# The third step's split of x, moved on VectorE from behind y's low half to behind the second shuffle

## The diff under test

In stage t = 2 the call `x_lo(t + 1)` stood behind `gated` and `y_rest` and ahead of the shared expert's sums. It now stands where the stages from the fourth on have it: behind the second shuffle, ahead of `shared_product(f, 0)`, the product of up with silu(gate). The instructions and semaphores are the same; only their order on VectorE differs, in this one stage.

```diff
@@ -1574,7 +1574,7 @@
                     variance(a)
                 if t == 2:
                     swap(t, 1)
-                elif has(t + 1) and t != 1:
+                if has(t + 1) and t != 1:
                     x_lo(t + 1)
                 if t == PAIRS + 1:
                     last_products(f)
@@ -1618,8 +1618,6 @@
                     later_weights_lo()
                 if in_parts(a):
                     y_rest(a)
-                if t == 2:
-                    x_lo(t + 1)
                 if has(f):
                     shared_sum(f, 0)
                     if t == PAIRS:
```

## The program it belongs to

```python
q, k, v, g = x@w_q+b_q, x@w_k+b_k, x@w_v+b_v, x@w_g+b_g     # 8 heads of 32
q, k = theta_shift(q), theta_shift(k)                       # rotation by position
sim = einsum('bhnd,bhsd->bhns', q, k / scale) * decay_mask  # causal, no softmax
ret = group_norm(einsum('bhns,bhsd->bhnd', sim, v)) * gn_weight + gn_bias
x = layernorm(x + (silu(g) * ret) @ w_o + b_o)

expert, score = top1(x @ router_w.T), sigmoid(top logit)    # 8 experts, 512 hidden
routed = (up * silu(gate)) @ down_proj[expert]              # from score * x
shared = (silu(x @ shared_gate_w) * (x @ shared_up_w)) @ shared_down_w
out = layernorm(x + shared + routed)
```

## Baseline

| | before |
|---|---|
| time, median of 3 (lowest to highest) | 558.79 us (558.39 to 558.9) |
| the profiled execution, its own time | 558.9 us |
| its span in the profile | 557.1 us |
| TensorE matmuls, busy | 537.1 us (96%) |
| VectorE, busy | 414.3 us (74%) |
| ScalarE, busy | 229.6 us (41%) |
| GpSimd, busy | 337.7 us (61%) |
| mean granted TensorE clock | 0.987 |

### Its profile

The page is one execution under the profiler, slowest core; times in us unless marked ns, Lnnn a source line. Parts: engine busy times, 40 slices in busy tenths (PEclk is TensorE's granted clock), DMA queues, the critical chain, the costliest instruction groups (busy, mean ns, idle before and its releaser), DMA issues.

```text
span 557.1 us, 11796 instructions
## 1 busy us (share of the span) xinstructions
PE 537.1 (96%) x3830; PEld 453.8 (81%) x3830; DVE 414.3 (74%) x892; ACT 229.6 (41%) x410; POOL 337.7 (61%) x330
## 2 busy tenths in 40 slices
PE   8999995999999999999999889999999999999994
PEld 6777894789789789789788678888888888888884
DVE  5896988787987987987977778767866666666664
ACT  4435550355453353353354855133333333333331
POOL 1956674395495385785485385616786556566644
PEclk9999996999999999999999999999999999999998
DMA  8920503403623503603366713855586665565651
GB/s 267 318 94 3 188 3 111 153 2 50 238 94 63 204 1 51 216 1 117 113 251 243 289 53 118 277 181 188 189 195 202 198 189 177 175 198 194 198 181 38
DMA packets 46555, 83.82 MB, mean 150 GB/s; under 512 B 11361, under 2 KB 30577, under 8 KB 46481
## 3 DMA queue, kind: packets, MB, share of 16 engines
q1 hardware_dynamic: 38720, 64.52, 35.0%
q0 software_dynamic: 6112, 15.40, 10.4%
q10 hardware_dynamic: 1664, 3.15, 1.6%
HBM read 61.11 MB, written 22.34 MB: 150 GB/s over the span
## 4 chain that ended last, share of the span: by engine, by line
PE 81%; issue 6%; POOL 5%; DMA 3%; SPq 2%; DVE 2%; ACT 0%; POOLq 0%; DVEq 0%; ACTq 0%
PE duo L1740 46%; PE duo L2199 10%; PE duo L2030 4%; PE duo L1820 3%; PE duo L1845 3%; PE duo L2209 3%; PE duo L1902 3%; PE duo L2034 2%; POOL rstd L1014 2%; PE duo L2020 1%; DMA x_in<-x_t 1%; DMA rot<-rotation 1%; PE duo L2085 1%; PE duo L1934 1%; PE duo L2012 1%
## 5 line engine op out<-in xcount | busy, mean ns | idle before, releaser
L1740 PE MATMUL duo<-w_gu_hi,xsT 128*128 x320 | 107.2, 397 | 0.0
L1740 PE MATMUL duo<-x1T,wsgu 128*128 128x512 f32 x384 | 90.9, 393 | 0.7 <-DVE x1T L1241 0.7
L1740 PEld LDWEIGHTS duo<-x1T,wsgu 128*128 128x128 f32 x384 | 71.4, 188 | 15.9 <-DVE x1T L1241 1.2
L1151 POOL DMA_INDIRECT out_rows<-of,seat x39 | 39.6, 1014 | 56.5 <-DVE of L1697 54.2
L1740 PEld LDWEIGHTS duo<-w_gu_hi,xsT 128*128 128x128 f32 x320 | 59.7, 188 | 11.2
L1740 PE MATMUL duo<-w_gu,xsT 128*128 x160 | 62.0, 387 | 0.0
L1652 DVE SCALAR_TENSOR_TENSOR eh<-duo,seat,e_act 128x512 f32<-128x512 f32 x38 | 28.5, 751 | 40.1 <-PE duo L1740 40.1
L977 POOL TENSOR_TENSOR turned<-turned,swapped 128x1024 f32<-128x1024 f32 x16 | 38.6, 2410 | 30.8 <-DVE swapped L1215 30.8
L1224 DVE TENSOR_TENSOR sims<-duo,causal 128x512 f32<-128x512 f32 x64 | 41.0, 683 | 18.1 <-ACT sims L719 18.0
L719 ACT ACTIVATE sims<-duo 128x256 f32<-128x256 f32 x64 | 21.1, 382 | 74.3 <-PE duo L1820 74.0
L1142 POOL DMA_INDIRECT xz<-xz_d,seat x39 | 45.8, 1174 | 8.9 <-issue 8.7
(11 more groups left out here) (214 smaller groups left out, 1291.7 us busy)
## 6 DMA issues: line engine op xcount, KB each, us to landing
dn_rest<-dn_lo_d SPq DMA_DIRECT2D x39, 512.0 KB
w_gu<-L_ffn_gate_up_proj SPq DMA_DIRECT2D x8, 1024.0 KB, 9.0
x_in<-x_t SPq DMA_DIRECT2D x8, 512.0 KB, 5.4
x_res<-L_attn_x SPq DMA_DIRECT2D x8, 512.0 KB, 4.0
dn_raw<-L_ffn_down_proj SPq DMA_DIRECT2D x8, 512.0 KB, 7.6
dn_hi_d<-dn_top SPq DMA_DIRECT2D x8, 512.0 KB, 4.7
dn_lo_d<-dn_low SPq DMA_DIRECT2D x8, 512.0 KB, 5.4
xz_d<-zs SPq DMA_DIRECT2D x8, 512.0 KB, 4.3
```

The lines of the kernel that those rows point to most:

```text
L1151: pool.indirect_dma_start(out, bass.IndirectOffsetOnAxis(ap=seat[:, s, 1:2], axis=0), of[:, s % OUTS, :], None).then_inc(sig.out_done[s % ...
L1740: last = mm(out_, left(a, k), right(b, k), start=start and k == 0 and n == 0, stop=stop and k == kt - 1 and n == len(PASSES) - 1)
```

## A guess before measuring

The prediction took TensorE, busy for 96% of the span, to bound the kernel. It subtracted the pause and the slow clock: 558.8 - 5.8 - 2.9 = 550.1 us, range 549.0 to 552.4, with 0.93 for faster.

## Timing with the edit

New time over old: 0.9857, so faster.

| | before | after |
|---|---|---|
| time, median (lowest to highest) | 558.59 us (557.92 to 558.9), 4 runs | 550.52 us (550.08 to 551.0), 4 runs |
| the profiled execution, its own time | 558.9 us | 550.5 us |
| its span in the profile | 557.1 us | 548.7 us |
| TensorE matmuls, busy | 537.1 us | 534.0 us (97%) |
| VectorE, busy | 414.3 us | 407.6 us (74%) |

The ratio of the times is 0.9857, with a 95% interval of 0.984 to 0.9874. The kernel became faster by 8.1 us. VectorE's busy time fell by 6.7 us although it does the same work, and TensorE's by 3.1 us although its matmuls are the same ones. The first fall comes from the split, which is no longer held, and most of the second from matmuls that run at full clock again.

The account below looks back on a forecast made before the run.

Parts of the forecast that it names:

- What held the split: Split at its old place: its two subtractions take 8.53 us because VectorE is kept off a shared SBUF path until GpSimd pauses.
- What is not held: Sums behind the split: reading PSUM for one operand, they should not be held beside GpSimd's tensor operations.
- The cost at the new place: Behind the second shuffle: the split costs about 1.25 us, delays the product by 0.45, and a later 0.66 idle absorbs that.
- The feared case, 563 us: Power operations hold the split until 72.85, later GpSimd run holds the sums; product chain some 4 us late; slower had 0.03.
- TensorE's pause: After the third step's output product: TensorE waits 5.89 us for VectorE's sum into x_res; 5.8 of it is won.
- TensorE's clock: Matmuls behind the pause: without it the clock should not fall, 0.72 + 1.28 + 0.73 + 0.20 = 2.9 us more won.
- What remained of it: Later steps: they start earlier by the same amount as was won and keep their order.

## Looking back

### Why the prediction was right, and the size of its parts

The forecast was 550.1 us, in a range of 549.0 to 552.4; measured were 550.52. The main cause of the gain is that the split of x (two VectorE subtractions, all operands in SBUF) no longer meets a run of GpSimd tensor operations, which held VectorE for about 7 us (8.53 us for two subtractions that take 1.26 now), stopped TensorE for 5.89 us and then left it at a low clock for another 2.74 us of lost time.

- **What held the split.** The forecast read 8.53 us for two subtractions, against 1.36 for a like pair, as VectorE being kept off a shared path to SBUF until GpSimd pauses. That was right as to the hold and what ends it; that a path to SBUF is shared is inferred, from operations with an input in PSUM not being held. With a gap made in GpSimd's run after its first or its second operation, the split ended 0.55 us behind that operation, as it had ended 0.56 us behind the third, and the time fell from 558.3 us to 551.6 with the first gap and to 555.5 with the second, without moving the split at all. One foreign subtraction from SBUF and SBUF, put into the run in the changed kernel, took 6.02 us and brought the time back to 557.6. The Trainium skill, "SBUF — State Buffer", Who interferes with whom, says that a VectorE instruction with two SBUF inputs contends with a GpSimd instruction that reads SBUF; these runs agree for GpSimd's operations of 128x1024 (6.02 us against 0.68 with one input in PSUM), but not for its power operations of 128x16, which also read SBUF and held nothing.
- **What is not held.** The forecast said that the sums behind the split, with one operand in PSUM, would run freely beside the same GpSimd operations. Right: they took 0.68 us, and so did an extra operation of that kind. It did not speak of copies; a copy with a single SBUF input was held for 5.76 us, a reduction was not (0.68).
- **The cost at the new place.** Forecast 1.25 us for the split and 0.45 of delay for the product behind it; measured 1.26 and 0.42. A later idle time of VectorE, 0.66 us, was to take the delay up; it shrank to 0.35. With a third subtraction put beside the two the time was 550.99 us. GpSimd's power operations of 128x16 held none of them. The feared case, 563 us, needed that hold and a second one, of the sums beside GpSimd's later run; neither occurred.
- **TensorE's pause.** Forecast 5.8 of 5.89 us won; in the trace after, no pause is left, so all 5.89.
- **TensorE's clock.** Forecast 2.9 us, taken from the lengths of four groups of matmuls; measured on the chain 2.74 us (7.11 us of work before, 4.37 after, in the same stretch, with a granted clock of 0.54 over it before). The difference is mostly the second set of similarities, which was to take 0.94 us and takes 1.07. A pause of 3.45 us given to TensorE alone, with VectorE free, led to the same slow matmuls in the profiled execution, 2.93 us for the projection, so the term belongs to the pause. The Trainium skill, "TensorE: Matmul & The Clock Gate", HAM oscillation, describes such a fall behind idle gaps; the granted clock of 0.54 behind the 5.89 us agrees.
- **What remained of it.** The forecast let the later stages move up unchanged. The second projection of the fourth stage comes 8.53 us earlier and the end of the span 8.4, so 0.1 us is lost on the way. The medians differ by 8.07 us, which makes the forecast's 8.7 for the gain 0.6 too large; 0.2 of that is the kernel before, which the forecast took at 558.8 us and which has a median of 558.59 here. The rest is the smaller clock term and the spread of the runs.

How close the kernel before was to the edge is shown by moving one half of the split alone: the other half, left at its old place, ended 0.27 us ahead of GpSimd's run, took 0.68 us, and the kernel ran in 550.54 us, as fast as with both moved. With both at the old place the second began 0.34 us ahead of GpSimd's run and took 7.93. So it isn't the new place that is good, nor the old one that is bad; what counts is not to be caught.

### What to carry to other kernels

An elementwise VectorE operation that takes ten times its usual length, with its inputs long ready, should be laid beside GpSimd's timeline: if it ends about its own length behind the last of a run of GpSimd tensor operations, it was held. Moving it out of the run, or letting GpSimd wait for it between two operations (a gap of 0.64 us here), freed it; an operation of the same size with one operand in PSUM was not held at all (0.68 us), but the split itself was not tried in that form. A start 0.34 us ahead of the run did not save the operation; one that ended 0.27 us ahead of it was free, and nothing between was tried. The length of the run counts and not that of one operation, so GpSimd's work that nobody waits for is better not stacked into one block beside VectorE's critical work. A pause of several microseconds of TensorE is to be priced with the slow matmuls that can come behind it, here 2.74 us on top of 5.89 and 1.36 on top of 3.60.

### What the runs showed of the hardware

- A held VectorE operation is not let in between GpSimd operations that follow one another without a gap: one that started at 84.23 us, during the first, ended at 90.25, behind the third. A gap that a semaphore wait made let it in at once, and GpSimd's next operation started 0.64 us behind its last. The Trainium skill, "SBUF — State Buffer", SBUF: two separate sides, says that whichever starts first has the shared ports for its whole instruction and the other is blocked. Here the one held had waited for up to three instructions, and in the kernel before it was VectorE's subtraction, recorded from 82.37 us, that was held by GpSimd's, recorded from 82.71; the measurement decides. Whether the recorded starts are exact to 0.34 us no run shows.
- GpSimd's own operations did not get longer by it: 2.41, 2.37 and 2.34 us beside a held VectorE, 2.43, 2.41 and 2.41 without.
- A copy of 128x512 float32 within SBUF is held (5.76 us), a reduction of the same input is not (0.68 us). The same page, Who interferes with whom, states both, and these two lengths agree.
- An operation with two SBUF inputs is held in the fused form too (scalar_tensor_tensor, 6.02 us), and an operation with one input in PSUM is not (0.68 us).
- Beside two GpSimd power operations of 128x16, 5.81 us together, subtractions from SBUF and SBUF kept their 0.68 us. Whether the small inputs or the kind of operation makes the difference was not tried.
- After a pause of 1.27 us TensorE's matmuls kept their speed (0.94 us for the first similarities and 1.66 for the projection). After 3.45 us the clock fell in some executions and hardly in others, 553.41 to 557.02 us for one kernel, with a mean granted clock from 0.998 down to 0.989. In the profiled execution, behind 3.45 us, the first similarities took 1.66 us. After 3.60 us, in another kernel's profile, they still took 0.94 us and the projection behind them 2.60, so the length of the pause alone does not settle what follows; after 4.43, 4.70 and 5.89 us the first ones took 1.66 or 1.67.
